# Taking the experts' blocks two at a time on TensorE

## What was changed

TensorE's loop over blocks steps by two: the ups of blocks i and i + 1, the gate rows due at i, the spread, the downs of i - 8 and i - 7, the gate rows due at i + 1, the second spread where each block has its own, then the norm's pieces of i and of i + 1. Buffers, waits and the programs of the other engines are as they were.

```diff
--- before.py
+++ after.py
@@ -578,16 +578,7 @@
             pe.wait_ge(S("chan"), at(st, "chan") + 8)
             gates_in(0)
             gates_in(1)
-            for i in range(SPREAD_LAG, LN3[7] + 4 if st == 3 else BLOCKS + LAG + 5):
-                if i < BLOCKS:
-                    up(i)
-                if gates_at(st, i) is not None:
-                    gates_in(gates_at(st, i))
-                if (i - SPREAD_LAG) % KS == 0 and i - SPREAD_LAG < BLOCKS:
-                    spread((i - SPREAD_LAG) // KS)
-                j = i - LAG
-                if 0 <= j < BLOCKS:
-                    down(j)
+            def norms(i):
                 if st == 3:
                     for n in range(8):
                         if i == LN3[n] + 3:
@@ -605,6 +596,24 @@
                         ln_var(pe, st + 1, behind(i, 3))
                     if behind(i, 2) is not None:
                         ln_centre(pe, st + 1, behind(i, 2))
+
+            for i in range(SPREAD_LAG, LN3[7] + 4 if st == 3 else BLOCKS + LAG + 5, 2):
+                for u in (i, i + 1):
+                    if u < BLOCKS:
+                        up(u)
+                if gates_at(st, i) is not None:
+                    gates_in(gates_at(st, i))
+                if i - SPREAD_LAG < BLOCKS:
+                    spread((i - SPREAD_LAG) // KS)
+                for j in (i - LAG, i + 1 - LAG):
+                    if 0 <= j < BLOCKS:
+                        down(j)
+                if gates_at(st, i + 1) is not None:
+                    gates_in(gates_at(st, i + 1))
+                if KS == 1 and i + 1 - SPREAD_LAG < BLOCKS:
+                    spread(i + 1 - SPREAD_LAG)
+                norms(i)
+                norms(i + 1)
 
         def gates_at(st, i):
```

## The program it belongs to

```python
h = gelu(tokens @ w1[e] + b1[e])              # e over 8, 4, 8, 8 experts
y = h @ w2[e] + b2[e]                         # hidden width 64, 128, 256, 64
out = out + combine[:, e:e + 1] * y           # combine: softmax of the two best, else 0
...
x = x + mixer(_ln_c(x)); t = t + experts(_ln_t(t))
```

## The kernel as it stood

| what | value |
|---|---|
| median of 3 runs | 2640.09 us (2640.06 to 2647.96) |
| profiled execution, span | 2643.1 us |
| mean granted clock of TensorE | 0.722 |
| TensorE matmuls busy | 1351.8 us (51%) |
| VectorE, ScalarE, GpSimd busy | 1440.6, 642.3, 819.1 us |
| ups (L523), 896 records | 271.2 us busy |
| downs (L560), 896 records | 243.9 us busy |
| gelus (L659), 448 of 128x512 | 281.2 us busy, mean 685 ns |

### One profiled run, no edit

The page is one execution under the profiler, slowest core; times in us unless marked ns, Lnnn a source line. Parts: engine busy times, 40 slices in busy tenths (PEclk is TensorE's granted clock), DMA queues, the critical chain, the costliest instruction groups (busy, mean ns, idle before and its releaser), DMA issues.

```text
span 2643.1 us, 19499 instructions
## 1 busy us (share of the span) xinstructions
PE 1351.8 (51%) x6686; PEld 589.2 (22%) x6686; DVE 1440.6 (55%) x2088; ACT 642.3 (24%) x1023; POOL 819.1 (31%) x870
## 2 busy tenths in 40 slices
PE   2637422289771000000000003879967999978889
PEld 1434221242340000000000001234433222224432
DVE  7999999956555211011011016649546555567566
ACT  2301200056110010000000003534025666620043
POOL 1000000077337877777777767100000000000000
PEclk8655655579885555555555555899978999989989
DMA  9200000000006211111111110001000000000000
GB/s 396 121 1 0 1 0 0 20 13 14 14 20 14 69 20 20 14 20 20 14 20 15 19 19 10 2 6 19 1 1 4 1 1 1 1 7 0 0 3 30
DMA packets 62795, 62.99 MB, mean 24 GB/s; under 512 B 42980, under 2 KB 56692, under 8 KB 60276
## 3 DMA queue, kind: packets, MB, share of 16 engines
q1 hardware_dynamic: 36692, 52.16, 6.6%
q0 software_dynamic: 26016, 9.69, 3.2%
HBM read 21.68 MB, written 40.11 MB: 23 GB/s over the span
## 4 chain that ended last, share of the span: by engine, by line
PE 31%; POOL 28%; DVE 26%; issue 12%; ACT 1%; DMA 0%; POOLq 0%; DVEq 0%; SPq 0%; ACTq 0%
POOL rows L1890 20%; DVE keys L2153 13%; PE bank L898 8%; PE bank L523 7%; PE bank L560 7%; POOL keys L2035 5%; POOL scratch_start L1882 2%; PE bank L460 2%; DVE x_pair L1457 2%; PE bank L428 2%; PE bank L545 2%; POOL wide L1905 1%; DVE keys L2151 1%; PE bank L556 1%; DVE wide L466 1%
## 5 line engine op out<-in xcount | busy, mean ns | idle before, releaser
L1890 POOL DMA_INDIRECT rows<-scratch_row,idx_ring x544 | 534.4, 982 | 165.8 <-issue 165.8
L809 DVE TENSOR_TENSOR hid<-hid,bank 128x512 f32<-128x512 f32 (+1 forms) x320 | 272.9, 895 | 217.8 <-PE bank L545 216.0
L1539 PE MATMUL bank<-ident,last 128*20 128x128 f32 x3 | 0.8, 409 | 740.7 <-DVEq L1736 740.7
L2153 DVE TENSOR_TENSOR keys<-keys 128x1024 f32<-128x1024 f32 (+1 forms) x388 | 353.3, 952 | 7.3
L659 ACT ACTIVATE hid<-bank,weights_odd 128x512 f32<-128x512 f32 x448 | 281.2, 685 | 175.0 <-PE bank L523 173.3
L1704 DVE COPY idx_ring<-src_i 128x32 int32 (+1 forms) x17 | 3.5, 205 | 547.6 <-DMA rows<-scratch_row,idx_ring 547.5
L523 PE MATMUL bank<-wide,weights_odd 64*128 64x512 f32 x896 | 271.2, 687 | 18.2 <-ACT hid L659 18.0
L560 PE MATMUL bank<-hid,weights_odd 128*64 128x512 f32 x896 | 243.9, 625 | 0.5 <-DVE hid L809 0.5
L845 POOL MEMSET wide<- 128x132 f32 (+2 forms) x3 | 1.0, 333 | 677.5 <-DVEq L1137 336.2
L2035 POOL DMA_INDIRECT keys<-scratch_sorted,weights_odd x128 | 123.6, 966 | 221.2 <-DVEq L2206 179.7
L1539 PEld LDWEIGHTS bank<-ident,last 128*20 128x20 f32 x3 | 0.3, 112 | 741.2 <-DVEq L1736 741.2
(11 more groups left out here) (422 smaller groups left out, 2050.8 us busy)
## 6 DMA issues: line engine op xcount, KB each, us to landing
scratch_sums<-wide SPq DMA_DIRECT2D x12, 2048.0 KB, 35.7
rows<-scratch_row,idx_ring POOLq DMA_INDIRECT x544, 2.3
scratch_sums<-sums SPq DMA_DIRECT2D x17, 384.0 KB, 2.5
scratch_start<-wide SPq DMA_DIRECT2D x2, 2048.0 KB, 9.3
a_dst_e<-scratch_start SPq DMA_DIRECT2D x1, 4096.0 KB, 12.7
keys<-scratch_sorted,weights_odd POOLq DMA_INDIRECT x136, 2.3
x_pair<-in_x SPq DMA_DIRECT2D x1, 2048.0 KB, 8.2
edge_i<-in_L_ffn_edge_index SPq DMA_DIRECT2D x1, 2048.0 KB, 13.0
```

Of the source, the lines that this page charges most:

```text
L809: v.tensor_tensor(blocks, blocks, bank[4 + b][:, :].unsqueeze(1).broadcast_to([P, KS, 512]), ALU.mult).then_inc(S("scaled"), 1)
L1890: g.indirect_dma_start(out=rows[:, b, c, :], out_offset=None, in_=row_d[:, :], in_offset=at(idx_ring[:, b, c:c + 1])).then_inc(s_gath[b], 16)
L2153: m = v.tensor_tensor(o, p, q, op)
```

## Timing with the edit

Change in run time: +0.78%.

| what | before | after |
|---|---|---|
| median | 2640.98 us (2640.06 to 2647.96, 4 runs) | 2666.00 us (2664.63 to 2666.62, 4 runs) |
| profiled span | 2643.1 us | 2664.9 us |
| ups busy, downs busy | 271.2, 243.9 us | 248.2, 237.9 us |

The ratio is 1.0078 (interval 1.0057 to 1.0099): 25 us slower, where 12 us less had been forecast. The pairs of matmuls got cheaper as expected, and the kernel lost elsewhere.

The account below looks back on a forecast made before the run. TensorE was taken to set the pace in stage 5 and nearly so in stage 7; 35 us gained by fewer group changes less 23 lost to new waits gave net 12, 2640 to 2628 us, 8 times in 10 between 2608 and 2649.

Parts of the forecast that it names:

- The step that failed: TensorE's new waits in stages 1, 3 and 5, priced by length alone: 23 us lost in the sum.
- What the pairs save: Joints down to down and up to up: 0.34 us a pair; 22 us stage 5, 5 stage 7, 8 stages 1 and 3.
- the joint of two downs: Stage 5: the second down in a row adds 0.79 us rather than 1.01, 0.22 saved; 0.17 taken for each joint.
- For stage 7, 5 us were forecast: Stage 7, TensorE nearly sets the pace: 16 pairs at 0.34 us saved each, 5 us.
- The new wait: Next pair's second up waits for gelus behind ScalarE's root: 2.0 us a norm, seven in stage 5, five in stage 1.
- The step that let half of stage 1's waits replace old idle time: Stage 1: five norms stall for 10 us, partly in place of old idle time, so 5 us counted.
- 4 us were forecast for its waits: Stage 3: a centre and a variance stand together in some pairs and wait for ScalarE between them, 4 us lost.
- The forecast of stage 1: Stage 1: a share of the 8 us saved in stages 1 and 3, against 5 us lost to waits.
- The forecast's case for a slower kernel, 2654 us: Gain only 18 us, norms of stages 1, 3 and 5 stall for 32 us; slower by over 0.3% given 0.15.
- the joint of two ups: In the slower case it saves nothing, its halves already overlapping; the main forecast took 0.17 us for it.

## Looking back

### Why the prediction was wrong

**The step that failed.** The forecast priced each new wait of TensorE at its own length and put nothing for the granted clock behind it. By stage it had stage 5 at 8 us less, stage 7 at 5 less, and stages 1 and 3 together at 1 more. The profiled executions show 0.3 more, 1.6 less, and 14.2 + 8.0 = 22.2 more. Of these 33 us between forecast and result, about 16 are the clock behind the waits of stages 1 and 5, as worked out below.

**What the pairs save: right in size.** Two ups and two downs in a row were to save 0.34 us a pair in stage 5; they saved 0.36 (4.10 us in place of 4.46). The working behind it had some luck: it set 1.87 us, start to start, against a single down's modelled duration of 1.08, found 0.22 for the joint of two downs, and took 0.17 for both joints. Start to start, the downs save 0.16 and the ups 0.20. The whole saving of stage 5 was put at 22 us. With the change left whole and only ScalarE's square root moved behind the second gelu, the stage took 304.2 us against 326.0 before: 21.8. For stage 7, 5 us were forecast and 1.6 measured (102.7 to 101.1 us). From the first up of its loop to the last two ups the pairs save 6.1 us (62.1 in place of 68.3). Behind that 4.5 are lost again, 3.3 of them in waits for VectorE's products, of which the kernel before has none there: without ups, two spreads now stand back to back. The forecast had no such term.

**The new wait: right in cause and length, slightly too many.** The forecast had a wait of 2.0 us for each norm, since ScalarE's root stands between the two gelus and now waits for a variance at the pair's end. The trace has 2.01 us: seven in stage 5 as forecast, four in stage 1 where five were counted, one in stage 3. The step that let half of stage 1's waits replace old idle time there was wrong too: TensorE's wait for VectorE ahead of the centre, 1.06 us before, is still 0.98.

**What follows a wait: missing.** After eight of the eleven waits of stages 1 and 5 the granted clock of TensorE fell from 1.00 to 0.50, that is from 2.4 to 1.2 GHz. It read 0.57, 0.54, 0.70 and 0.70 over the 5.7 to 7.2 us behind the four waits of stage 1, where the kernel before had 1.00, and two downs took 3.68 us in place of 1.94. An estimate of the loss, (1 - clock) times length over those four windows, gives 3.1 + 3.2 + 1.7 + 1.7 = 9.8 us, more than the 8.0 us of the waits themselves. In stage 5 four of seven waits were followed by it, in 6 us windows at 0.72, 0.72, 0.72 and 0.75: about 1.6 us each, 6.5 us in all by the same estimate. The Trainium skill, "TensorE: Matmul & The Clock Gate", Part 1, says that the half rate is the default state and activity releases it, and the trace agrees: the levels are 0.50 and 1.00, and the fall comes after idle time.

**The sum again.** Stage 5: 21.8 saved, 14.1 lost to waits and 6.5 to the clock, which would leave it 1.2 us shorter; it measured 0.3 longer. Stage 1: 14.2 us longer, of which the waits are 8.0 and the clock 9.8, less what the pairs saved. Stage 3: 8.0 us longer; 4 us were forecast for its waits, and it has one of 2.0, three of 1.17, and 1.3 more for VectorE ahead of a spread (2.11 in place of 0.78), 6.8 us. The clock fell here too: it was 0.50 over the 6 us behind the 2.01 us wait, and 0.85 over the last 70 us of the stage, where the kernel before had 1.00 over its last 61. The forecast of stage 1 was no change (2 or 3 us saved, 5 lost), and that is where most of the loss arose.

**The main cause, and what shows it.** The change is slower because it puts the norm's variance behind the pair, while ScalarE's square root stays between the pair's two gelus. That makes TensorE stand 2.01 us for a gelu twelve times, and its clock drops to half behind nine of these waits. With only ScalarE's root moved behind the pair's second gelu in stages 1 and 5, the paired kernel took 0.9944 of the kernel before, where the change took 1.0078. With pairs everywhere but where a norm piece is due, it took 0.9919. With nothing paired and nothing moved, and only such a wait added, it took 1.0093, and the clock fell to 0.50 there too. So the wait is enough without pairs, and pairs without the wait ran at 1.00 in stage 5. Whether pairs make the fall likelier once there is a wait is not shown: in stage 5 it came after four of seven waits of 2.0 us with pairs, and after one of seven of 1.9 us without. The dose is seen in stage 5 of three paired kernels: with the root moved, no such wait and 304.2 us; with the even block's norm pieces put right behind the two ups, seven waits of 1.2 us and 314.5 us at clock 1.00; in the change itself, seven of 2.0 us and 326.3 us with the clock down after four.

**What stays open.** With the norm's pieces moved as in the change but no block paired, stages 1 and 5 have no new wait above 0.7 us, and the kernel still took 1.0080: 16 us in stage 3 (waits of 1.2 us and one of 2.1 for VectorE) and 9 in a convolution stage that nothing touched, both at a lower clock (0.77 against 0.82, and 0.86 against 0.91). And stage 3 was 5 us longer than before also in the kernel that pairs blocks only where no norm piece is due, with the clock at half for a while. No run took the moved pieces out of stage 3 alone. So part of stage 3's 8 us may be the clock's own play and not the waits of the change. Why a wait of 2.0 us drops the clock in one place and not in another, these runs do not tell.

The forecast's case for a slower kernel, 2654 us, had the direction and was half right in its reasons. It put all waits at 32 us, and stages 1, 3 and 5 have 29 (8.0, 6.8 and 14.1). But it took the joint of two ups to save nothing, where it saves 0.20 us, and it had no term for the clock either.

### What to carry to other kernels

When the order on one engine changes, lay the other engines' fixed orders beside it: a piece that another engine wants between two items must not end up behind both of them on the first. Price a wait of a TensorE that had none by its length and by the clock behind it. In the changed kernel the clock added about half of the waits' length in stage 5 and more than the whole in stage 1; behind waits of 1.2 us in stage 5 it added nothing. Group matmuls of one shape where nothing else is due, and move the consumer's item along with the producer's.

### What the runs showed of the hardware

- Waits of 1.2 us in otherwise dense work left TensorE's clock at 1.00 seven times out of seven; waits of 2.0 us were followed by half clock after four of seven in stage 5, and after all four in stage 1, where another wait of about 1 us stands in each group. With no pairs, waits of 1.9 us did so once in seven, and waits of 2.7 us three times in three. No length parts the two cases: one wait of 1.59 us (stage 1, one wait added to the kernel before) had full clock behind it, another of 1.57 (stage 3, pairs split where a piece is due) had half.
- The joint of two float32 ups from 64 partitions, or of two downs into 64, saves 0.16 to 0.20 us: 1.92 us for two ups, start to start, in place of 2 x 1.06, and 1.86 for two downs in place of 2 x 1.01.
- A stage that no edit touched took 250 us at a mean clock of 0.86 in one kernel and 241 us at 0.91 in another. Here a difference of some 9 us arose with the clock, far from the edit.
